# Layer 1 of a two-layer graph kernel: stages re-ordered, one one-hot mask per group written by ScalarE, 342 found tiles

**Trace summary.** The page is one execution under the profiler, slowest core; times in us unless marked ns, Lnnn a source line. Parts: engine busy times, 40 slices in busy tenths (PEclk is TensorE's granted clock), DMA queues, the critical chain, the costliest instruction groups (busy, mean ns, idle before and its releaser), DMA issues.

```text
span 3113.2 us, 107001 instructions
## 1 busy us (share of the span) xinstructions
PE 2980.0 (96%) x41366; PEld 2648.0 (85%) x41366; DVE 2628.6 (84%) x3885; ACT 1085.0 (35%) x2563; POOL 2298.0 (74%) x2421
## 2 busy tenths in 40 slices
PE   3999999999999999999799999999999999999998
PEld 3999999999999999999688888888788888888886
DVE  8777777878777777777689999899898999999986
ACT  2111111111111111111455555455455545555553
POOL 6777777777777777777477777777777777777774
PEclk9999999999999999999699999999999999999998
DMA  4111111111111111111233333333333333333332
GB/s 125 29 29 29 29 29 29 29 29 29 29 29 29 29 29 29 29 29 28 76 64 61 62 61 57 60 59 61 56 62 57 61 60 59 61 58 61 60 57 46
DMA packets 215841, 148.42 MB, mean 48 GB/s; under 512 B 120887, under 2 KB 196966, under 8 KB 215272
## 3 DMA queue, kind: packets, MB, share of 16 engines
q1 hardware_dynamic: 137992, 100.77, 13.4%
q0 software_dynamic: 77312, 40.51, 13.1%
HBM read 134.44 MB, written 8.22 MB: 46 GB/s over the span
## 4 chain that ended last, share of the span: by engine, by line
POOL 34%; issue 12%; PE 5%; DVE 1%; ACT 0%; DMA 0%; POOLq 0%; DVEq 0%; ACTq 0%
POOL xg L563 34%; PE ps L639 2%; PE ps L602 1%; PE ps L724 1%; PE ps L652 0%; PE ps L678 0%; DVE room L1103 0%; DMA xg<-h_table,idx 0%; PE ps L706 0%; PE ps L622 0%; DVE room L1018 0%; DVE row_var L977 0%; DVE room L1016 0%; DVE p_left L1014 0%; DVE blocks L1032 0%
## 5 line engine op out<-in xcount | busy, mean ns | idle before, releaser
L563 POOL DMA_INDIRECT xg<-h_table,idx x2414 | 2286.0, 947 | 779.5 <-issue 722.0
L639 PE MATMUL ps<-h,blocks 128*128 128x448 f32 x9968 | 2150.6, 372 | 67.5 <-DVE blocks L1032 62.5
L639 PEld LDWEIGHTS ps<-h,blocks 128*128 128x128 f32 x9968 | 1843.6, 189 | 276.4 <-issue 62.2
L1032 DVE TENSOR_TENSOR blocks<-scratch,ps 128x896 fp32r<-128x896 int16 x712 | 768.6, 1080 | 19.5 <-issue 13.9
L1103 DVE TENSOR_TENSOR room<-coef,ps 128x702 f32<-128x702 f32 (+1 forms) x522 | 606.7, 1204 | 5.2 <-issue 0.4
L907 ACT ACTIVATE p_left<-ps 78x128 f32<-78x128 f32 (+2 forms) x262 | 64.4, 246 | 1375.7 <-PE ps L665 1046.2
L1041 DVE SCALAR_TENSOR_TENSOR scratch<-ramp_sb,scratch,ps 128x448 f32<-128x448 f32 x712 | 481.3, 676 | 24.4 <-PE ps L639 16.0
L1046 DVE TENSOR_REDUCE xg<-scratch 128x32 f32<-128x448 f32 x712 | 441.6, 620 | 25.9
L724 PE MATMUL ps<-room,xg 128*32 128x52 f32 (+2 forms) x21882 | 391.3, 209 | 11.1 <-issue 5.7
L724 PEld LDWEIGHTS ps<-room,xg 128*32 128x32 f32 x21882 | 345.1, 109 | 29.6 <-issue 12.0
L1114 DVE TENSOR_TENSOR aggT<-aggT,ps 64x128 f32 (+1 forms) x262 | 74.1, 283 | 316.7 <-PE ps L703 268.1
(11 more groups left out here) (110 smaller groups left out, 1106.7 us busy)
## 6 DMA issues: line engine op xcount, KB each, us to landing
xg<-h_table,idx POOLq DMA_INDIRECT x2414
rows_b<-typ_short SPq DMA_DIRECT2D x130, 258.0 KB
scratch<-q_short SPq DMA_DIRECT2D x260, 96.0 KB
rows_b<-dst_short SPq DMA_DIRECT2D x130, 126.0 KB
coef<-in_edge_dram SPq DMA_DIRECT2D x130, 54.0 KB
att_tab<-p_table SPq DMA_DIRECT2D x393, 8.1 KB
p_table<-room SPq DMA_DIRECT2D x8, 297.0 KB, 3.7
X<-in_x_dram SPq DMA_DIRECT2D x7, 224.0 KB, 4.8
```

Of the source, the lines that this page charges most:

```text
L563: pool.indirect_dma_start(xg[:, g.q, t - g.s * J, :], None, h_table[n], bass.IndirectOffsetOnAxis(ap=idx[:, t:t + 1], axis=0)).then_inc(L. ...
L639: last = pe.matmul(found_ps[b], blocks[:, b, c, :], h_2[:, a, c], start=(c == 0 and a == 0), stop=(c == NCH - 1 and a == 1))
L1032: dve.tensor_tensor(blocks[:, b], q_b[:, g.b, i, :].unsqueeze(1).broadcast_to([P, NCH, P]), block_ps.unsqueeze(2).broadcast_to([P, NCH, P] ...
```

**Old kernel.**

| what | value |
|---|---|
| time, median of 3 | 3119.96 us (3119.22 to 3120.47) |
| the profiled execution | 3115.03 us, span 3113.2 us |
| TensorE busy | 2980.0 us (96%) |
| weight loads busy | 2648.0 us (85%) |
| VectorE busy | 2628.6 us (84%) |
| ScalarE busy | 1085.0 us (35%) |
| GpSimd busy | 2298.0 us (74%) |

**Task.**

```python
h = jnp.maximum(_layernorm(x, axis=-1), 0.0)
x = x + _L0_gnn_ref(h, edge_index, edge_weight1, edge_attr_3, edge_attr_5, L0_gnn_W)
h = jnp.maximum(_layernorm(x, axis=-1), 0.0)
x = x + _L1_gnn_ref(h, ..., src, dst, edge_type_86)
# in layer 1
x = h[src]
y = h[dst]
c = w_comp[etype]
xb = jnp.einsum('ei,bio->ebo', x, weight)
msg = jnp.einsum('eb,ebo->eo', c, xb)
x_hat = x @ A1_w.T + A1_b
y_hat = y @ A2_w.T + A2_b + rel_emb[etype]
a = jnp.tanh(jax.nn.relu(jnp.sum(x_hat * y_hat, axis=-1) / scale))
nei = jax.ops.segment_sum(a[:, None] * msg, dst, num_segments=N)
```

**Modification.** In layer 1 alone:

- Found tiles: groups 0 to 7 find two tiles, as before; from then on each third group finds two and the others three, where before every other group found three. That makes 342 found tiles in place of 322, and 1,221 gathered in place of 1,241.
- The mask of a group's second found tile is written by ScalarE: seven times the absolute difference between the block numbers and a column (128 x 128 each), and then one Relu of one minus that over all 896 columns. VectorE writes the first mask and, in groups of three, the third. The first and the second mask of a group are written in the step before the one that finds its rows.
- TensorE finds all of a group's tiles in one piece at the start of a step, and then sums the quarters of group s-3, does the attention rows of group s, the projection of group s-2, and the edge sums of group s-1. One more group is in flight.
- VectorE begins a step with the scores of the preceding group and ends it with the first mask of the following one. ScalarE's order is changed to suit.

The diff, cut to its core (blank lines are left out too):

```diff
@@ -61,7 +61,7 @@
 LOOP = [1, FULL // TWELVE - 1]
-NP = [[3] * FULL, [2 if s < 8 else 3 if s == FULL - 1 else 3 - s % 2 for s in range(FULL)]]
+NP = [[3] * FULL, [2 if s < 8 or s % 3 == 1 else 3 for s in range(FULL)]]
 NPM = max(max(np) for np in NP)
@@ -472,7 +486,10 @@
-                    wait(sp, L.block_set, g.tiles_before(n, -1))
+                    wait(sp, L.block_set, g.blocks_before(n, -1))
+                    if n == 1:
+                        sp.nop().then_inc(L.load_go, 1)
+                        wait(sp, L.second_set, g.full_order() - 2)
                     sp.nop().then_inc(L.load_go, 1)
@@ -629,10 +646,13 @@
-                def find_rows(tiles):
-
-                    for i, j, b, o in tiles:
-                        pe.wait_ge(L.block_set, o)
+                def find_rows(g):
+                    for at, (i, j, b, o) in enumerate(g.found_tiles(n) if g else []):
+                        if n == 1 and at == 1:
+                            pe.wait_ge(L.second_set, g.full_order())
+                        else:
+                            pe.wait_ge(L.block_set, g.blocks_before(n) + (at if n == 1 and at > 1 else at + 1))
                         wait(pe, L.taken, o - 2)
@@ -672,7 +692,7 @@
                     wait(pe, L.oT_set, g.order() - 1)
-                    wait(pe, L.added, g.order() - 1)
+                    wait(pe, L.o_set, g.order() - 1)
                     for c in range(cq):
@@ -684,7 +704,7 @@
                     pe.wait_ge(L.oT_set, g.order())
-                    wait(pe, L.o_set, g.order() - 1)
+                    wait(pe, L.added, g.order() - 1)
                     pe.nop().then_inc(L.turn_go, 1)
@@ -739,26 +759,24 @@
                 def step_1(gs):
-                    tiles = gs[0].found_tiles(n) if gs[0] else []
-                    find_rows(tiles[0:1])
+                    find_rows(gs[0])
+                    if gs[3]:
+                        sum_quarters(gs[3])
+                    if gs[0]:
+                        attention_rows(gs[0])
                     if gs[2]:
                         project_in_quarters(gs[2])
-                    find_rows(tiles[1:])
-                    if gs[2]:
-                        sum_quarters(gs[2])
-                    if gs[0]:
-                        attention_rows(gs[0])
                     if gs[1]:
-                        sum_edges(gs[1], gs[2])
-                    elif gs[2]:
-                        place_rows(gs[2])
+                        sum_edges(gs[1], gs[3])
+                    elif gs[3]:
+                        place_rows(gs[3])
...
                         pe.wait_ge(L.recounted, k)
-                        return over_steps(pe, k, step_1 if n else step_0, 2, look_beyond)
-                    return all_steps(pe, step_1 if n else step_0, 2, look_beyond)
+                        return over_steps(pe, k, step_1 if n else step_0, 2 + n, look_beyond)
+                    return all_steps(pe, step_1 if n else step_0, 2 + n, look_beyond)
@@ -870,6 +888,17 @@
+                def second_block(g):
+                    i, j, b, o = g.found_tiles(n)[1]
+                    act.wait_ge(L.q_in[g.b], g.full_order2() * 16)
+                    wait(act, L.found, o - 2)
+                    for c in range(NCH):
+                        act.activation(blocks[:, b, c, :], q_b[:, g.b, i, :], ACT.Abs, bias=block_of[:, c:c + 1], scale=-1.0)\
+                           .then_inc(L.second_apart, 1)
+                    act.wait_ge(L.second_apart, g.full_order() * NCH)
+                    act.activation(blocks[:, b], blocks[:, b], ACT.Relu, bias=1.0, scale=-1.0).then_inc(L.second_set, 1)
                 def placing(g):
@@ -885,7 +914,7 @@
                     act.wait_ge(L.summed, g.order())
-                    wait(act, L.turned, g.order() - 1)
+                    wait(act, L.projected if n else L.turned, g.order() - 1)
                     bank = G_ps[:, 0:hh, 0:cq * HW].rearrange("p h (c w) -> p h c w", c=cq)
@@ -897,6 +926,7 @@
                     wait(act, L.turned, g.order() - 1)
+                    wait(act, L.placed, g.order() - 1)
                     act.activation(oT_sb[:, 0:hh, 0:w], oT_ps[:, 0:hh * w].rearrange("p (h w) -> p h w", h=hh),
@@ -906,26 +936,38 @@
-                def step(gs):
+                def step_0(gs):
                     if gs[2]:
                         copy_G(gs[2])
-                    if n == 1 and gs[0]:
-                        one_hots(gs[0])
-                    if n == 1 and gs[2]:
-                        copy_oT(gs[2])
-                    if n == 1 and gs[1]:
-                        attention(gs[1])
-                    if n == 1 and gs[0]:
-                        last_edges(gs[0])
                     if gs[1]:
...
+                def step_1(gs):
+                    if gs[4]:
+                        copy_oT(gs[4])
+                    if gs[3]:
+                        copy_G(gs[3])
+                    if gs[2]:
+                        attention(gs[2])
+                    if gs[1]:
+                        one_hots(gs[1])
+                        last_edges(gs[1])
+                    if gs[3]:
+                        placing(gs[3])
+                    if gs[4]:
+                        copy_o(gs[4])
+                    if gs[0] and not gs[0].tail:
+                        second_block(gs[0])
                 def one_pass(k):
...
                         act.wait_ge(L.moved_on, k * (2 + 2 * n))
-                    return over_steps(act, k, step, 2, look_beyond)
+                    if n == 0:
+                        return over_steps(act, k, step_0, 2, look_beyond)
+                    second_block(Group(0, 0, k))
+                    return over_steps(act, k, step_1, 3, look_beyond, 1)
@@ -1105,15 +1147,20 @@
-                def add(g):
-                    base = dve.value_load(bases[0:1, n, bass.ds(g.s, 1)], min_val=0, max_val=NPAD)
+                def window_of(g):
+                    return dve.value_load(bases[0:1, n, bass.ds(g.s, 1)], min_val=0, max_val=NPAD) if g else None
+                def add(g, base):
                     dve.wait_ge(L.placed, g.order())
+                    if n == 1 and not g.tail:
+                        dve.wait_ge(L.oT_set, g.order() + 1)
                     wait(dve, L.added, g.order() - 1)
...
-                def step(gs):
+                def step_0(gs):
                     new, old, back = gs[0], gs[1], gs[3]
@@ -1123,19 +1170,41 @@
                         if i == 0 and back:
-                            add(back)
-                    if n == 1 and old:
-                        scores(old)
+                            add(back, window_of(back))
                     if old:
...
                         block_rows(new, tile)
-                    if n == 1 and old:
-                        coefficients(old)
                     if old:
                         spread(old)
+                def first_blocks(g):
+                    for tile in g.found_tiles(n)[0:1] if g else []:
+                        block_rows(g, tile)
+                def step_1(gs):
+                    following, new, old, back = gs[0], gs[1], gs[2], gs[5]
+                    tiles = new.found_tiles(n) if new else []
+                    base = window_of(back)
+                    if old:
+                        scores(old)
+                    if back:
+                        add(back, base)
+                    if old:
+                        nodes(old)
+                    for tile in tiles[0:1]:
+                        pick_rows(new, tile)
+                    for tile in tiles[2:]:
+                        block_rows(new, tile)
+                    if old:
+                        coefficients(old)
+                        spread(old)
+                    for tile in tiles[1:]:
+                        pick_rows(new, tile)
+                    first_blocks(following)
@@ -1217,6 +1289,8 @@
             dve.tensor_tensor(last_all[:], dst_all, dnext_all, ALU.not_equal).then_inc(windows_set, 1)
+            dve.scalar_tensor_tensor(out=block_of[:], in0=iota_col.broadcast_to([P, NCH]), scalar=float(NCH),
+                                     in1=iota_row[:, 0:NCH], op0=ALU.mult, op1=ALU.add).then_inc(windows_set, 1)
             dve.tensor_scalar(is_node, iota_col, float(NREL), None, ALU.is_ge).then_inc(is_node_set, 1)
```

More of the change, by code:

```diff
@@ L149, in tiles_before, with blocks_before, full_order @@
         return self.k * sum(NP[n]) + in_loop(lambda s: sum(NP[n][0:max(s, 0)]), self.i, self.r + later)
+    def blocks_before(self, n, later=0):
+        if n == 0:
+            return self.tiles_before(n, later)
+        return self.k * (sum(NP[n]) - FULL) + in_loop(lambda s: sum(NP[n][0:max(s, 0)]) - max(s, 0), self.i, self.r + later)
+    def full_order(self):
+        return self.k * FULL + self.s + 1
     def found_tiles(self, n):
@@ L168, in wait, with over_steps @@
         eng.wait_ge(sem, n)
-def over_steps(eng, k, body, lag, look):
```

(18 more changed lines are left out.)

**Effect.** The edit cost 1.0% of the run time.

The changed kernel took 3152.03 us (median of four executions, three of them from 3151.26 to 3152.76), the kernel before 3119.95 us: a ratio of 1.0102, interval 1.0086 to 1.0119. It is slower by 32 us, where 15 us less were forecast. The fourth execution of the changed kernel took 10122.59 us at a mean granted clock of 0.27 (0.98 in the others) and is left out of the ratio.

The account below looks back on a forecast made before the run. The prediction took layer 1 to pass from GpSimd's gathers alone to GpSimd and TensorE at once: 3119.96 - 21 (TensorE's floor) + 6 (new waits) = 3105 us, with a range from 3094 to 3121.

Parts of the forecast that it names:

- GpSimd sets the pace before, and 20 gathers fewer are worth up to 25 us: Layer 1: GpSimd issues one gather per 1.249 us; twenty fewer save 25.0 us unless something else becomes slower than GpSimd.
- The path passes to TensorE at 35.1 us per three groups, and its floor allows a gain of about 21 us: Layer 1, from group 8: TensorE needs 35.1 us per three groups, against 35.6 us before, saving about 21 us.
- the 0.5 us: Layer 1, from group 8: gain per three groups that TensorE's floor allows, counted 41 times, about 21 us.
- 6 us are taken off for waits that appear when two engines have no slack: Layer 1, GpSimd and TensorE both without slack: new waits of 0.15 us per three groups reduce the gain by 6 us.
- VectorE is relieved and can work the new order; ScalarE's mask fits: Layer 1: VectorE loses 130 masks and gains 20 tiles; ScalarE's added 3.5 us per group fits in 11.7 us, off path.
- The way to the other side: Two-tile steps: ScalarE's work and VectorE's late picks delay TensorE, 0.8 us per three groups, ending at 3132 us; slower overall: 0.14.

**Why the prediction was wrong.**

The main cause of the 32 us: tiles found by TensorE in place of GpSimd's gathers were added until TensorE, and not GpSimd's gathers, set the pace of layer 1, and TensorE then had no time left to make up for what the loops of VectorE and ScalarE cost, above all the stalls at their jumps back. The new order of the steps added its own part. The 32 us are the sum of three terms, -13 + 26 + 19, each measured by leaving something out. "Without loops" stands for a kernel whose loops have 36 groups to a round in place of 12, so that each runs once and never jumps back:

- The kernel before with the 20 more found tiles alone, in the old order and without loops, took 0.9958 of the kernel before: 13 us less.
- The loops cost 26 us: without them, and with nothing else changed, the changed kernel went from 1.0102 to 1.0019 of the kernel before. In the old order with the 342 tiles it was 27 us (1.0046 to 0.9958).
- The new order of the steps, with ScalarE's mask, cost 19 us without the loops (1.0019 against 0.9958) and 17 us with them (1.0102 against 1.0046).

Step by step:

- *GpSimd sets the pace before, and 20 gathers fewer are worth up to 25 us.* Right as a bound. From 1600 to 3000 us the chain before is 96% gathers and the time between their issues, and the kernel before without loops ran at 1.0002, so the loops did not hold it back.
- *The path passes to TensorE at 35.1 us per three groups, and its floor allows a gain of about 21 us.* Right in kind, too large in size. The kernel that had only the 342 tiles and no loops gained 13 us (3102.31 against 3115.32 us), with a chain that is TensorE's to 99%. From group 21 to group 105 it took 35.05 us per three groups and the kernel before 35.56, the difference that was forecast. In the twelve steps before, from group 9, it took 140.9 us against 138.0 and lost, so the 0.5 us were not gained 41 times.
- *6 us are taken off for waits that appear when two engines have no slack (0.15 us per three groups).* This is the step that failed. In place of 6 us, what TensorE could not make up cost 45 us: 26 by the loops and 19 by the new order, of the latter some 10 by waits for one mask. The allowance was small and spread evenly, and was read from one window of ordinary steps. At each jump of the changed kernel VectorE stood still for 2.48 to 3.10 us and ScalarE for 4.10 to 4.72 us. Each jump made a step of 17.1 to 17.7 us in place of about 12.9, of which the next step gave back 0.8 to 2.4. The kernel before had its VectorE gaps of 0.89 to 1.89 us at the same places, and there they cost nothing. The ordinary steps of the changed kernel were slower than forecast as well, 35.6 us per three groups.
- *VectorE is relieved and can work the new order; ScalarE's mask fits.* Half right. VectorE's work fell (1388.63 to 1273.34 us in the same 1530 us) and ScalarE's mask cost 3.1 us per group, with 3.5 forecast. With the old 322 tiles the new order and ScalarE's mask together took only 1.0013. But less work is not fewer waits. VectorE writes the next group's first mask as the last thing of a step, TensorE waits for it, and VectorE waits for the first found row in turn (1.17 us in one ordinary step). With that mask moved ahead of two picks the changed kernel without loops went from 1.0019 to 0.9986, 10 us, and TensorE no longer waited for masks.
- *The way to the other side: waits in steps with two tiles, 0.8 us per three groups, 3132 us.* The rule behind it held (a wait adds up when TensorE has nothing left) and the place was wrong in the main. Steps with two tiles averaged 10.1 us in the changed kernel against 9.75 in the old order without loops (groups 24 to 96); the larger losses were at the jumps, in a step with three tiles.

How much of the loops' cost is the jumps is shown in part. In the changed kernel 24.8 of the 30.0 us between groups 9 and 105 lie in the three steps around the jumps. In the old order with 342 tiles it was 13.2 of 28.8, and the rest lies spread over the other steps of the loop. The loop also runs register instructions in every step, which work out addresses and semaphore counts from its index (12.7 per step on VectorE and 8.8 on ScalarE there, 2.0 and none without loops), and the unrolling removes them with the jumps; that these are the rest is likely and not shown.

That a jump stalls the engine is shown by the queue's times: 2.8 to 3.4 us from VectorE's taken branch to its next instruction, 0.1 us where the same branch is not taken. That it stalls because instructions must be fetched anew is inferred. The Trainium skill, "Runtime: NRT & Kernel Launch", section on instruction fetch mechanics, says that instructions are prefetched in sequence alone and that a taken branch to a page outside the window held must wait for a fetch. The traces agree as far as they go: one of the two instruction queues carried 254 packets in the changed kernel and 161 in the same kernel without jumps back, and the stalls were gone with them.

One thing more stays open. Without jumps and with the early mask the new order is still at 0.9986 where the old one is at 0.9958. TensorE waits for no mask in either, and three groups take 35.21 us in the one and 35.05 in the other; these 0.28% were not traced to a wait.

**What to carry to other kernels.**

Before shifting work from the slowest engine to the next one, ask what the slowest engine's lead has been hiding. Bring the engines level and every irregular stall of every engine lands on the path, so look at the period of the loops, not only at one ordinary step: compare the time of a whole iteration with twelve times a step. Where a loop's jump shows up as a gap with no releaser, fewer jumps (a longer unroll) have to come with the change that uses up the slack, since by themselves they gained nothing here. A long instruction queued ahead of the jump hides part of it. And when a step is re-ordered between two engines, what one writes last should not be what the other reads first.

**What the runs showed of the hardware.**

- From VectorE's taken branch to its queue's next instruction it took 2.78 to 3.40 us in the changed kernel's seven jumps of layer 1, and 3.55 to 4.55 us in the kernel before; on ScalarE of the changed kernel 4.75 to 5.38 us. A branch not taken, at a loop's end, took VectorE 0.1 us in both.
- How long the engine itself stands still depends on what is queued ahead of the jump. With 2.98 us of work there (the kernel before) VectorE's gap was 0.89 to 1.89 us. With a mask of 1.08 us (the changed kernel) it was 2.48 to 3.10 us. With a pick last (the changed kernel with the first mask written earlier) it was 3.27 to 3.85 us.
- Unrolled code as such was free here: three times the loop body did not slow the kernel before (1.0002), and in it GpSimd, which runs through layer 1 without a loop, had no gap over 0.3 us between gathers that had no releaser (1600 to 3000 us). In the changed kernel it had some of up to 1.8 us, whose cause is open.
- Absolute differences of 128 x 128 from int16 took ScalarE 2.14 us for seven in a row, 0.31 us each, though the profile gives each a mean of 388 ns. For instructions back to back the first start and the last end are what counts.
